# A new order of the joint stage: second layer over two half bodies, first layer a body later, exponentials ahead of activations

## The diff under test

Three orders are changed, TensorE's, ScalarE's and VectorE's, with the same operations. The second layer of a batch has its blocks 0 and 1 in body i = batch + 3, as before, and its blocks 2 and 3 in the body after that. The first layer of a batch goes from body batch + 1 to body batch + 2, and its tiles and the second layer's half blocks are put between the groups of spread rows from the first to the last. ScalarE does a body's two exponentials ahead of its first Gelu; VectorE forms the logits ahead of the gate ranks. The stage has one body more (24 for 23), and the lane loads are issued one batch earlier.

```diff
--- before.py
+++ after.py
@@ -1124,7 +1124,8 @@
         NHB = 3
         NAS = HEADS
         LAST_BLOCKS = -(-LAST_ROWS // P)
-        LAST = NB - 1 + LAG
+        LAST = NB + LAG
+        NEAR = UB // 2
         assert NB % PAIR == 0
         two = ExitStack()
         with two:
@@ -1250,7 +1251,7 @@
 
             def group_of(i):
 
-                return (i - LAG) // PAIR if LAG <= i <= LAST and (i - LAG) % PAIR == 0 else None
+                return (i - LAG) // PAIR if LAG <= i < NB + LAG and (i - LAG) % PAIR == 0 else None
 
             def cols_of(i):
                 return LAST_COLS if i == NB - 1 else BATCH
@@ -1294,6 +1295,7 @@
                                      ).then_inc(s_outst[i % NX], 16)
 
                 lanes(0)
+                lanes(1)
                 sp.dma_start(w1_sb[:, :, :], W1.rearrange("e f c -> f e c")).then_inc(s_w1, 16)
                 with nc.allow_non_contiguous_dma(reason="1024 biases, once"):
                     sp.dma_start(b1_sb[:, :, :], b1.rearrange("e (k f) -> f e k", f=P)).then_inc(s_w1, 16)
@@ -1303,7 +1305,8 @@
                 ffn_rows(0)
                 sp.dma_start(w2_sb[:, :, :, :], W2.rearrange("e (k f) c -> f e k c", f=P)).then_inc(s_w2, 16)
                 for i in range(1, NB):
-                    lanes(i)
+                    if i + 1 < NB:
+                        lanes(i + 1)
                     if i >= NX:
                         store(i - NX)
                     ffn_rows(i)
@@ -1412,17 +1415,18 @@
                         mm.then_inc(s_ex, 1)
 
                 def body(i):
-                    j, mine = i - LAG, i - 1
-                    blocks = blocks_of(j) if j >= 0 else 0
+                    j, mine = i - LAG, i - 2
                     now, ahead, behind = i < NB, i + 1 < NB, 1 <= i <= NB
                     front, back = (0, 1), (2, 3)
 
                     def second(b, experts):
-                        if b < blocks:
-                            layer2(j, b, experts)
+
+                        n = j if b < NEAR else j - 1
+                        if 0 <= n < NB and b < blocks_of(n):
+                            layer2(n, b, experts)
 
                     def first(f):
-                        if behind:
+                        if 0 <= mine < NB:
                             layer1(mine, f)
 
                     def rows(tri, heads):
@@ -1436,49 +1440,51 @@
                     rows(0, (0, 1, 2, 3))
                     if behind:
                         spread_am(i - 1)
+                    rows(1, (0,))
+                    second(2, front)
+                    rows(1, (1,))
+                    second(2, back)
+                    rows(1, (2, 3))
                     first(0)
-                    rows(1, (0,))
+                    rows(2, (0,))
                     turn_now(0)
-                    rows(1, (1, 2))
+                    rows(2, (1, 2))
                     first(1)
-                    rows(1, (3,))
-                    rows(2, (0,))
+                    rows(2, (3,))
+                    second(3, front)
+                    rows(3, (0,))
+                    second(3, back)
+                    rows(3, (1,))
                     turn_now(1)
-                    rows(2, (1, 2))
+                    rows(3, (2,))
                     first(2)
-                    rows(2, (3,))
-                    rows(3, (0,))
+                    rows(3, (3,))
+                    rows(4, (0,))
                     turn_now(2)
-                    rows(3, (1, 2))
+                    rows(4, (1,))
                     first(3)
-                    rows(3, (3,))
+                    rows(4, (2, 3))
                     second(0, front)
-                    rows(4, (0,))
+                    rows(5, (0,))
+                    first(4)
+                    rows(5, (1,))
                     second(0, back)
-                    rows(4, (1, 2))
-                    first(4)
-                    rows(4, (3,))
-                    rows(5, (0, 1, 2))
-                    second(1, front)
-                    rows(5, (3,))
-                    second(1, back)
+                    rows(5, (2, 3))
+                    first(5)
                     rows(6, (0,))
-                    first(5)
                     if behind:
                         gather_sum(i - 1)
-                    rows(6, (1, 2))
-                    second(2, front)
-                    rows(6, (3,))
+                    rows(6, (1,))
+                    first(6)
+                    rows(6, (2, 3))
+                    second(1, front)
+                    rows(7, (0,))
                     if ahead:
                         turn_as(i + 1)
-                    rows(7, (0,))
-                    first(6)
-                    rows(7, (1, 2))
-                    second(2, back)
-                    rows(7, (3,))
+                    rows(7, (1,))
+                    second(1, back)
+                    rows(7, (2, 3))
                     first(7)
-                    second(3, front)
-                    second(3, back)
 
                 pe.wait_ge(s_w1, 32)
                 turn_as(0)
@@ -1548,8 +1554,8 @@
                     group, coming = group_of(i), group_of(i + 1)
 
                     def activate(f):
-                        if behind:
-                            gelu(i - 1, f)
+                        if 2 <= i < NB + 2:
+                            gelu(i - 2, f)
 
                     def copied(k):
                         if now:
@@ -1563,29 +1569,29 @@
                         if behind:
                             cut(i - 1, k)
 
-                    activate(0)
                     if behind:
                         weights(i - 1)
                     if group is not None:
                         gates(group)
+                    activate(0)
                     copied(0)
                     activate(1)
+                    parted(0)
                     copied(1)
                     activate(2)
                     copied(2)
-                    parted(0)
+                    parted(1)
                     activate(3)
-                    parted(1)
                     parted(2)
                     activate(4)
                     masked(0)
                     activate(5)
                     masked(1)
+                    activate(6)
                     if ahead:
                         copy_turned(i + 1)
-                    activate(6)
+                    masked(2)
                     activate(7)
-                    masked(2)
                     if coming is not None:
                         deviation(coming)
 
@@ -1801,43 +1806,44 @@
                             maxima(i, tri)
 
                     def gated(b):
-                        if b < blocks:
-                            combine(j, b)
+                        n = j if b < NEAR else j - 1
+                        if 0 <= n < NB and b < blocks_of(n):
+                            combine(n, b)
 
                     highest(0)
+                    if behind:
+                        logits(i - 1)
                     if group is not None:
                         gate_ranks(group)
-                    if behind:
-                        logits(i - 1)
                     highest(1)
+                    gated(2)
                     highest(2)
                     if behind:
                         payload(i - 1)
                     highest(3)
                     if behind:
                         residue(i - 1, 1)
+                    gated(3)
                     if group is not None:
                         gate_shares(group)
                     highest(4)
                     if behind:
                         residue(i - 1, 2)
-                    gated(0)
                     if ahead:
                         hots(i + 1)
                     highest(5)
                     if ahead:
                         sources(i + 1)
-                    gated(1)
+                    gated(0)
                     highest(6)
                     if behind:
                         sums(i - 1)
                     highest(7)
-                    gated(2)
                     if now:
                         top(i)
+                    gated(1)
                     if coming is not None:
                         gate_variance(coming)
-                    gated(3)
 
                 hots(0)
                 constants()
```

## The computation

```python
x = x + relu(adj @ (item_feat @ W_item.T + b_item) + (layernorm(x) @ W_user.T + b_user))
y = layernorm(x)
h = (y @ W_gat).reshape(M, HEADS, EXPERTS)            # 4 heads, 4 experts
e = leaky_relu((h * att_src).sum(-1)[src] + (h * att_dst).sum(-1)[dst], 0.2)
ee = exp(e - segment_max(e, dst)[dst])
alpha = ee / segment_sum(ee, dst)[dst]
agg = segment_sum(h[src] * alpha[:, :, None], dst).reshape(M, 16) + b_gat
scores = (layernorm(agg) * gamma + beta).reshape(M, HEADS, EXPERTS).mean(1)
topk_s, topk_i = top_k(scores, 2)
w = softmax(topk_s)
for ei in range(4):
    g = where(topk_i == ei, w, 0).sum(-1)
    hh = gelu(y @ W1[ei] + b1[ei])                    # 128 -> 256
    out += g[:, None] * (hh @ W2[ei] + b2[ei])        # 256 -> 128
x = x + out
```

## The kernel as it stood

| | before |
|---|---|
| median of 3 runs | 2580.67 us |
| the profiled execution, its time / its span | 2570.86 us / 2569.0 us |
| busy share of the span: PE, DVE, ACT, POOL | 85%, 85%, 41%, 40% |
| from 1900 to 2000 us: PE, DVE, ACT busy | 80.05, 87.68, 44.28 us |
| from 2300 to 2400 us: PE, DVE, ACT busy | 79.42, 85.90, 49.13 us |
| from 2500 to 2569 us: PE, DVE, ACT busy | 48.84, 39.67, 14.72 us |
| granted TensorE clock, 2300 to 2400 us | 0.91 of full speed |

### Its profile

The page is one execution under the profiler, slowest core; times in us unless marked ns, Lnnn a source line. Parts: engine busy times, 40 slices in busy tenths (PEclk is TensorE's granted clock), DMA queues, the critical chain, the costliest instruction groups (busy, mean ns, idle before and its releaser), DMA issues. The chain is left out here.

```text
span 2569.0 us, 38192 instructions
## 1 busy us (share of the span) xinstructions
PE 2171.0 (85%) x10080; PEld 1142.7 (44%) x10080; DVE 2172.5 (85%) x4852; ACT 1060.4 (41%) x2939; POOL 1027.9 (40%) x1007
## 2 busy tenths in 40 slices
PE   3599998899898999999999999982577778787877
PEld 3233343344343444545545444461245455555555
DVE  7699999999898997888878888863688888888885
ACT  2201111111111115777777767761444444444442
POOL 5300000000000017767676776006777777666400
PEclk9799999999999999999999999995788899889888
DMA  7599999999999999999999999965121221222110
GB/s 136 154 262 267 263 265 270 242 261 287 254 287 256 267 290 266 270 242 244 254 251 254 245 232 260 229 157 104 31 47 43 60 60 35 58 58 48 41 38 16
DMA packets 872083, 469.06 MB, mean 183 GB/s; under 512 B 83233, under 2 KB 863601, under 8 KB 871362
## 3 DMA queue, kind: packets, MB, share of 16 engines
q1 hardware_dynamic: 444386, 246.59, 40.6%
q10 hardware_dynamic: 396192, 211.20, 35.1%
q0 software_dynamic: 31296, 8.92, 3.5%
HBM read 449.33 MB, written 17.20 MB: 182 GB/s over the span
## 5 line engine op out<-in xcount | busy, mean ns | idle before, releaser
L806 PE MATMUL acc<-turned,h_items 128*128 128x512 f32 (+1 forms) x3120 | 1395.9, 596 | 78.0 <-DVE turned L1058 76.7
L1058 DVE STREAM_TRANSPOSE turned<-raw 128x2048 f32<-128x2048 f32 (+3 forms) x360 | 875.7, 2433 | 106.9 <-DMA raw<-in_adj_dram 80.4
L806 PEld LDWEIGHTS acc<-turned,h_items 128*128 128x128 f32 x3120 | 574.4, 192 | 762.2 <-issue 567.3
L719 POOL DMA_INDIRECT edge_lists<-pay,slot x480 | 466.8, 972 | 921.3 <-DVEq L373 749.2
L1323 POOL DMA_INDIRECT gath<-node_table,source x480 | 494.4, 1030 | 183.3 <-issue 143.9
L924 ACT ACTIVATE side_lane<-iota_lane,lane_edge 128x128 bf16<-128x128 bf16 x1472 | 441.3, 387 | 133.4 <-issue 64.7
L1688 DVE CUSTOM_DVE_ANT_0 junk<-as_rows,maskT 128x384 bf16<-128x384 f32 x640 | 323.6, 553 | 74.0 <-PE as_rows L1359 69.5
L1026 DVE TENSOR_SCALAR hot_blk<-iota_tail,valid 128x80 bf16<-128x80 bf16 x1472 | 242.0, 265 | 38.7 <-PE hist_ps L767 36.9
L1359 PE MATMUL as_rows<-asT,part_sel 96*128 96x384 bf16 x640 | 192.3, 368 | 46.5 <-DVE mx L1688 44.2
L1391 PE MATMUL hid<-yTu,w_sb 128*128 128x512 f32 (+1 forms) x320 | 195.3, 696 | 18.5 <-ACT hidden L1543 16.6
L1543 ACT ACTIVATE hidden<-hid,b_sb 128x512 f32<-128x512 f32 (+1 forms) x160 | 108.1, 676 | 185.8 <-PE hid L1391 185.1
(11 more groups left out here) (269 smaller groups left out, 1814.9 us busy)
## 6 DMA issues: line engine op xcount, KB each, us to landing
raw<-in_adj_dram SPq DMA_DIRECT2D x456, 256.0 KB
raw<-in_adj_dram ACTq DMA_DIRECT2D x456, 256.0 KB
raw<-in_adj_dram ACTq DMA_DIRECT2D x228, 320.0 KB
raw<-in_adj_dram SPq DMA_DIRECT2D x228, 320.0 KB
lane_bc<-edge_lanes SPq DMA_DIRECT2D x20, 768.0 KB, 5.1
edge_lists<-pay,slot POOLq DMA_INDIRECT x480
gath<-node_table,source POOLq DMA_INDIRECT x480
x_rows<-x ACTq DMA_DIRECT2D x20, 256.0 KB, 4.8
```

Of the source, the lines that this page charges most:

```text
L719: nc.gpsimd.indirect_dma_start(lists, bass.IndirectOffsetOnAxis(ap=slot[:, j:j + 1], axis=0), pay[:, j:j + 1], None, bounds_check=NBLK * C ...
L806: mm = nc.tensor.matmul(acc[par][:, 0:cols], h_items[:, COFF[c] + b, :], t[:, 0:cols // 32, b, :], start=False, stop=False, skip_group_che ...
L1058: v.transpose(turned[:, c % NT, 0:n].rearrange("p (g w) -> p g w", g=groups), span[:, 0:groups, piece * nb * 32:(piece + 1) * nb * 32]).th ...
```

## Timing with the edit

Faster: a run takes 1.6% less time than it did.

The changed kernel took 2531.53 us (median of 4 runs, 2530.89 to 2536.58), the kernel before beside it 2578.32 us (4 runs). The ratio is 0.9839, with a 95% interval of 0.9822 to 0.9855: 1.6% faster.

What follows compares the result with a forecast made beforehand. The prediction took VectorE to set the pace, waiting for rows from a held TensorE; 56 us won in the bodies minus 14 us at the end made 42 us, so 2538 us, 8 times in 10 between 2512 and 2568.

Steps and rivals of the forecast that it cites:

- VectorE sets the pace; its 4.7 us of waits a body can be given back: Steady joint stage: VectorE sets the pace, idling 25.2 us over 5.34 bodies; another order could give back 4.7 us a body.
- The rows come late because TensorE is held 20.6 us before blocks, by the combines: TensorE, 2000 to 2200 us: in-order waits of 20.6 us for combines, 12.4 for maxima, 5.2 for activations delay spread rows.
- The exponentials ahead of the Gelus save a table load: ScalarE: Gelu table no longer loaded both before and again after the exponential; no separate time was given.
- 3.5 us in 16 bodies, 56 us: Joint-stage bodies: 3.5 of VectorE's 4.7 us of waits come back in some 16 bodies, 56 us gained.
- The longer end gives 14 us back: After the last maxima: one more first-layer batch, 9.9 us, and two more second-layer blocks, 4.6 us, cost 14 us.
- The way to the other side: Rival: maxima wait as before at halved tensor clock, only the longer tail stays, 2595 us; slower by over 0.3%: 0.09.

## Afterwards

### Why the prediction was right, and where its reasons were not

**The cause of the gain.** The kernel became faster because two moves were made together: the first layer, a body later, went with the turns to places further back among the rows, and half of the second layer went into the room that this left in the first half of the body. Each alone gained no time: with only the first layer and the turns moved the kernel took 2573.84 us, with only the second layer spread (and the lane loads early enough) 2573.84 us, beside 2574.24 us for the kernel before. With both it took 2538.56 us, a ratio of 0.9861. A body went from 37.30 us to 36.23 with the first move, to 36.98 with the second, and to 34.52 with both: 2.78 us, twice the sum of the single gains (1.07 + 0.32). VectorE's waits for spread rows (the source terms that TensorE spreads and VectorE takes maxima of) show it, over 16 bodies: 57.1 us before, 40.4 and 52.5 with one move, 19.0 with both. One move alone makes a new crowd on TensorE: the moved tiles and the last turn meet the second layer's first block (14.6 us of waits ahead of the fifth group of maxima, none of that size before), or the half second layer meets tiles and turns (TensorE's transposes, which ScalarE copies out) in the first half (35.1 us ahead of the second group). In that second crowd TensorE had 3.7 us of work between two rows where four maxima cover 1.9 us.

Two things stay open. The first move has parts (the first layer's batch, the places of its tiles, of the turns and of ScalarE's copies) that were never run one by one, so which of them is needed is not shown. And the second crowd ran at a granted clock of 0.50 of full speed, the first (the fifth group) at 1.00; no run sets apart what the order cost there and what the clock did. Over the bodies the mean granted clock was 0.89 before and 0.90 after, so a higher mean clock is not what the gain came from.

**"VectorE sets the pace; its 4.7 us of waits a body can be given back."** Right in the main. From bodies 5 to 18 a body became 2.99 us shorter, and the waits for rows and blocks account for most of it: 59.7 us of idle time ahead of maxima and combines before, 23.1 after, 36.6 of the 41.8 us. The rest are VectorE's busy time, 4.7 us less (maxima that need not wait start 0.48 us after one another and overlap), and smaller gaps. A part of the 4.7 us was no wait for TensorE: of the 2.8 us idle ahead of combines between 2000 and 2200 us the row puts 0.7 down to TensorE, and 2.7 us still stood there after.

**"The rows come late because TensorE is held 20.6 us before blocks, by the combines."** This step failed. A block of the second layer and its combine take turns on one output bank, and TensorE's idle time ahead of blocks was its largest, so that alternation was taken for the cause. But 42.9 of the 57.1 us that VectorE waited in 16 bodies stood ahead of the third group of maxima, where no second layer runs; only 13.8 us stood ahead of the groups from the fifth on, where it does. In the kernel before, the early waits came from turns and first-layer tiles that wait for ScalarE: in one body 1.08 us for a copy and 1.05 us for a Gelu, with VectorE waiting 2.15 us for the row behind them. The alternation had its own weight only once most of these were gone: with the second layer alone put back into the changed kernel the time was 2564.50 us and VectorE waited 13.0 us in 14 bodies for the blocks themselves, against 1.0 us in the kernel before.

**"The exponentials ahead of the Gelus save a table load."** True and worth nothing on its own: ScalarE's loads ahead of a Gelu fell from 22 to 14 in the stretches of 14 bodies (one of the 22 began just ahead of the stretch), but ScalarE was busy only 247 of 522 us. The exponentials and logits moved alone made the kernel 0.22% slower, because the first Gelu then waits for the logits and TensorE's next tile for that Gelu: 38.0 us of new waits ahead of the second group. What they are worth hangs on the rest: with the first layer and the turns moved and the second layer left in one body, they took the kernel from 2573.84 to 2564.50 us, with intervals of the ratio that do not overlap (0.9982 to 1.0009 and 0.9934 to 0.9970). In the full change, undoing them cost 0.2% with intervals that do (0.9861, 0.9839 to 0.9884, against 0.9839, 0.9822 to 0.9855); whether they help there stays open.

**"3.5 us in 16 bodies, 56 us."** Somewhat too much: 2.99 us in 14 bodies (41.8 us), 4.4 us in the last body up to its last maximum, 4.9 us by the start of body 5: 51.1 us. A wait ahead of the second group, which the order before did not have, kept 15.5 us. It stands in the bodies without gate ranks: TensorE waits 1.62 us for the maxima's way back, the half block put behind it runs at half the granted clock (2.08 us for eight products at 0.50 of full speed, 1.16 us later in the same body at 1.00), and VectorE has only its logits there to cover it. In the bodies with ranks the half block is as slow, and the ranks cover it. The 3.5 of 4.7 us was a choice and not worked out from the step that failed. It asked only that most of VectorE's waits go, whatever their cause, so that it came out near is in part luck.

**"The longer end gives 14 us back."** 11.4 us: the stretch behind the last maximum went from 55.8 to 67.2 us. Its two terms, 9.9 us for a batch of first layer and 4.6 us for two blocks, do not add up one by one: the end grew by 13.7 us with the first layer and the turns alone, by 7.9 us with the spread second layer alone, by 11.4 us with both. With 51.1 us won that makes 39.7 us in the profiled executions; the medians differ by 46.8 us, the forecast was 42. The two errors, 4.9 us too much in the bodies and 2.6 us too much at the end, took each other off in part.

**The way to the other side**, that the maxima would wait as much as before behind the spread work and only the longer end would remain, comes nearest to what each of the two moves does alone: the waits fell only to 40.4 and 52.5 of 57.1 us, and the longer end took back most of what the bodies had won. With both moves together the waits fell to 19.0 us. The half clock that this way names is real, and the 15.5 us that were left stand behind it.

TensorE's order is what makes all these waits possible. In the trace before, a spread row whose bank was free at 2266.1 us was multiplied only at 2269.5 us, behind a first-layer tile. The Trainium skill, "TensorE: Matmul & The Clock Gate", section "Step-by-step: what each phase is for", says that "the MATMULs themselves stay in program order". The trace agrees: that row came behind the tile that stands ahead of it in the program.

### What to carry to other kernels

When one engine's order feeds another, the largest idle time of the feeder need not be the reason for the other's waits: sort the waiting engine's waits by their place in the loop body and look at what stands just ahead of each place. Work that is moved out of one crowd must find a place that is not crowded itself, so parts of such a change can be worthless one by one and good together; a test of each alone would have thrown out both here. When a result is finished later, look at everything that stands behind its store in the same queue: the spread second layer alone took 2661.18 us, and 2573.84 us once the lane loads were issued a batch earlier.

### What the runs showed of the hardware that was not expected

A load of ScalarE's table cost its own length and no more. In the trace before, a copy ended at 2265.58 us, the load ran from 2265.60 for 1.28 us, the Gelu began at 2266.90, 1.32 us from end to start; of the 63 loads in that trace 40 came with less than 1.4 us between the activations on either side. The Trainium skill, "ScalarE: Activation LUTs", section "What ACT_TABLE_LOAD costs", gives about 1283 ns for the load, which the traces have exactly (1283 ns, mean), and about 1380 ns of drain on top; no drain of that size shows here.

Short pauses of TensorE were dear beyond their length. In the kernel after, in a body without gate ranks:

```profile
2124.59 2.06 PE L1372 MATMUL am_rows_and_sums<-am_cut,hotT 128*128 128x8 bf16 x72 [1.62 <-DVE am_cut L1625]
...
2127.95 2.08 PE L1411 MATMUL experts<-w_sb,hidden 128*128 128x128 f32 x8
...
2130.38 0.56 DVE L1694 CUSTOM_DVE_ANT_0 junk<-as_rows,maskT 128x384 bf16<-128x384 f32 x1 [0.87 <-PE as_rows L1362]
...
2132.17 0.56 DVE L1694 CUSTOM_DVE_ANT_0 junk<-as_rows,maskT 128x384 bf16<-128x384 f32 x1 [1.22 <-PE as_rows L1362]
...
2135.47 1.16 PE L1411 MATMUL experts<-w_sb,hidden 128*128 128x128 f32 x8
```

Behind a pause of 1.62 us eight float32 products took 2.08 us at a granted clock of 0.50 of full speed, which is the level of 1.2 GHz; later in the same body eight such products took 1.16 us at 1.00, which is 2.4 GHz. Behind a pause of 3.35 us in the kernel before, a tile took 2.08 us at 0.50 for 1.02 at 1.00. The mean clock of the long stretch, 0.89 and 0.90, hides this: nearly all of the 15.5 us that VectorE still waits ahead of its second group stand behind such slow work.
